# The adapters of the conditional down projection moved into the free rows of its last input tile

### Which function is being tuned?

```python
def lora_add(base, inp, A, B):
    Ab = A[layer_idx][lora_indices]
    Bb = B[layer_idx][lora_indices]
    t = jnp.einsum('bri,bni->bnr', Ab, inp)
    return base + jnp.einsum('bor,bnr->bno', Bb, t) * SCALE
gate = lora_add(jnp.einsum('bnh,fh->bnf', x, W_gate), x, A_gate, B_gate)
up = lora_add(jnp.einsum('bnh,fh->bnf', x, W_up), x, A_up, B_up)
act = jax.nn.silu(gate) * up
down = lora_add(jnp.einsum('bnf,hf->bnh', act, W_down), act, A_down, B_down)
```

### Which lines change?

The 32 free rows of the last input tile hold the adapters: rows 96 to 127 of that tile of `act_hi` and `act_lo` take the high and low parts of t. As the factors differ for each pair of samples, the 96 rows of weights are copied once per pair: `filled_hi` and `filled_lo` (128 rows, 4 pairs, 512 columns) hold in rows 0 to 95 the same weights four times, in rows 96 to 127 each pair's factors. ScalarE writes the high copies and VectorE the low ones, 96x512 elements for each output block; the ordinary split of the weights now covers four tiles (512 columns) instead of five. Per block and token half TensorE runs 12 products of 512 columns and 6 of 256, where it ran 15 and 2. The factors are split once instead of twice, and ScalarE moves the low factors into place. A weight buffer is loaded again only once the low copies out of it are made as well. Apart from this, the load of the indices is issued by SyncE as its third transfer instead of by ScalarE as its first.

```diff
--- before.py
+++ after.py
@@ -237,7 +237,10 @@
                                                       for n, name in enumerate(("m2_copy", "diff", "part_sum", "up0", "gate0", "gate1")))
-        b_down = place("b_down", [P, PAIRS, H], F32R, at["act_hi"] + 20 * KB)
+        filled_hi = place("filled_hi", [P, PAIRS, H], F32R, at["act_hi"] + 20 * KB)
+        filled_lo = place("filled_lo", [P, PAIRS, H], F32R, at["t"])
@@ -312,6 +315,7 @@
         b1_hi_done, b1_ready = sem("b1_hi_done"), sem("b1_ready")
+        tail_hi_done, tail_done, filled_rows = sem("tail_hi_done"), sem("tail_done"), sem("filled_rows")
         b1_copied = [sem(f"b1_copied{n}") for n in range(2)]
@@ -361,15 +365,15 @@
-        def k_rows(ph, k):
-            return F0_TAIL if ph.name == "cond down b" and k == k_count(ph) - 1 else P
+        def full_columns(ph):
+            return columns(ph) - P * (ph.name == "cond down b")
@@ -402,9 +406,20 @@
-        def piece_rows(p):
-            return (b_rows, piece_cols(p)) if p < NKD else (b_down, slice((p - NKD) * BP, (p - NKD + 1) * BP))
+        def down_cols(p):
+            return slice((p - NKD) * BP, (p - NKD + 1) * BP)
+        tail_rows = slice(0, F0_TAIL)
+        def tail_weights(ph, o):
+            return w_raw[tail_rows, (ph.s0 + o) % 2, full_columns(ph):columns(ph)].rearrange("p (a n) -> p a n", a=1).to_broadcast([F0_TAIL, PAIRS, P])
+        def out_cols(o):
+            return slice(o * P, (o + 1) * P)
@@ -655,6 +670,8 @@
                 n = columns(ph)
+                if ph.name == "cond down b" and 2 * i + jj > 1:
+                    sp.wait_ge(tail_done, 2 * i + jj - 1)
                 if ph.kind == "gate_up":
@@ -679,12 +696,16 @@
                     sp.wait_ge(w_ready, here.before)
+                    if ph.part == 0 and here.before < ph.t0:
+                        sp.wait_ge(tail_done, here.before - named["cond down b"].t0 + 1)
                 if here.slot == 2:
-            for item in start:
+            for n, item in enumerate(start):
+                if n == 2:
+                    sp.dma_start(ids0[:, :], d["ids0"]).then_inc(ids_in[0], 16)
                 if item[0] == "w":
@@ -757,7 +778,7 @@
                         if ph.name == "cond down b" and o == 1:
-                            sp.wait_ge(b_first_done, NBP)
+                            sp.wait_ge(b_first_done, NKD)
                             sp.wait_ge(b_ready, NBP)
@@ -949,12 +970,15 @@
-                s, n = slot(ph, jj, i), slice(0, columns(ph))
+                s, n = slot(ph, jj, i), slice(0, full_columns(ph))
                 if ph.prep == "split":
                 nc.scalar.activation(w_hi[:, s, n], w_raw[:, s, n], ACT.Copy).then_inc(w_hi_done, 1)
+                if ph.name == "cond down b":
+                    o = 2 * i + jj
+                    nc.scalar.activation(filled_hi[tail_rows, :, out_cols(o)], tail_weights(ph, o), ACT.Copy).then_inc(tail_hi_done, 1)
@@ -968,7 +992,10 @@
                 raw = b_raw[quarter(3), :, cols]
-                rows, to = piece_rows(p)
+                if p >= NKD:
+                    nc.scalar.activation(filled_hi[quarter(3), :, down_cols(p)], raw, ACT.Copy).then_inc(b_hi_done, 1)
+                    return
+                rows, to = b_rows, cols
                 nc.scalar.activation(b_hi[quarter(3), p % 2, :, 0:n], raw, ACT.Copy).then_inc(b_hi_done, 1)
@@ -988,14 +1015,21 @@
+            def low_factors_to_place():
+                act.wait_ge(b_ready, NBP)
+                for p in range(NKD, NBP):
+                    last = nc.scalar.activation(filled_lo[quarter(3), :, down_cols(p)], b_hi[quarter(3), p % 2, :, :].bitcast(F32), ACT.Copy)
+                last.then_inc(filled_rows, 1)
                     for pair in (2 * c, 2 * c + 1):
-                        for row in (0, 1):
-                            last = nc.scalar.activation(t_rows[quarter(row), 0, pair_tokens(pair)], gated[quarter(pair), 0, 0:PT], ACT.Copy)
+                        last = nc.scalar.activation(act_hi[quarter(3), NKD - CUT - 1, pair_tokens(pair)], gated[quarter(pair), 0, 0:PT], ACT.Copy)
                     last.then_inc(t_hi_rows, 1)
@@ -1218,6 +1252,7 @@
                 if ph.name == "cond down b":
+                    low_factors_to_place()
                     hi_of_t_down()
@@ -1228,7 +1263,6 @@
-            act.dma_start(ids0[:, :], d["ids0"]).then_inc(ids_in[0], 16)
             act.wait_ge(warm_zero, 1)
@@ -1395,15 +1429,23 @@
-                s, n = slot(ph, jj, i), slice(0, columns(ph))
+                s, n = slot(ph, jj, i), slice(0, full_columns(ph))
                 dve.wait_ge(w_hi_done, ph.t0 + 2 * i + jj)
+            def tail_lo(ph, o):
+                dve.wait_ge(tail_hi_done, o + 1)
+                lo(filled_lo[tail_rows, :, out_cols(o)], tail_weights(ph, o), filled_hi[tail_rows, :, out_cols(o)]).then_inc(tail_done, 1)
                 raw, hi = b_raw[quarter(3), :, cols], b_hi[quarter(3), p % 2, :, 0:cols.stop - cols.start]
-                rows, to = piece_rows(p)
+                if p >= NKD:
+                    lo(hi, raw, filled_hi[quarter(3), :, down_cols(p)]).then_inc(b_ready, 1)
+                    return
+                rows, to = b_rows, cols
                 if by_copy(p):
@@ -1426,8 +1468,7 @@
                     for pair in (2 * c, 2 * c + 1):
-                        for row in (2, 3):
-                            last = lo(t_rows[quarter(row), 0, pair_tokens(pair)], gated[quarter(pair), 0, 0:PT], t_hi[quarter(pair), 0, 0:PT])
+                        last = lo(act_lo[quarter(3), NKD - CUT - 1, pair_tokens(pair)], gated[quarter(pair), 0, 0:PT], t_hi[quarter(pair), 0, 0:PT])
                     last.then_inc(t_lo_rows_done, 1)
@@ -1781,6 +1822,7 @@
                     lo_of_t_down()
+                    dve.wait_ge(filled_rows, 1)
                     first_weights(named["ffn0 gate/up a"])
@@ -1855,11 +1897,17 @@
                         tile_lo(ph, 0, 1)
+                        if ph.name == "cond down b":
+                            dve.wait_ge(up_ready, CH * NKD)
+                            for oo in range(2):
+                                tail_lo(ph, oo)
                         small_t(ph)
                         tile_lo(ph, o // 2 + 1, o % 2)
+                        if ph.name == "cond down b":
+                            tail_lo(ph, o + 2)
                     if ph.name == "cond1" and o == 0:
@@ -2182,7 +2230,7 @@
                 g0 = ph.g0 - CH * k_count(ph)
-                ks = range(k_count(ph))
+                ks = range(full_columns(ph) // P)
@@ -2194,7 +2242,7 @@
                 return sums(down_bank(ph, o, c), P, s, 0, ks, lambda k, r: hi[0:r, k, chunk(c)],
-                            lambda k, r: lo[0:r, k, chunk(c)], rows=lambda k: k_rows(ph, k), before=input_ready,
+                            lambda k, r: lo[0:r, k, chunk(c)], before=input_ready,
                             stop=not has_adapters(ph))
@@ -2204,11 +2252,18 @@
                     return adapters(down_bank(ph, o, c), P, b1_rows, o * P, 0, c)
-                pe.wait_ge(b_first_done, NBP)
-                pe.wait_ge(b_ready, NBP)
+                pe.wait_ge(tail_done, o + 1)
+                pe.wait_ge(filled_rows, 1)
+                pe.wait_ge(act_ready, CH * (NKD - 1) + c + 1)
                 pe.wait_ge(t_hi_rows, CH + c + 1)
                 pe.wait_ge(t_lo_rows_done, CH + c + 1)
-                return adapters(down_bank(ph, o, c), P, b_down, o * P, 0, c)
+                for half in range(2):
+                    pair, to = 2 * c + half, down_bank(ph, o, c)[:, pair_tokens(half)]
+                    hi, lo = (x[:, NKD - CUT - 1, pair_tokens(pair)] for x in (act_hi, act_lo))
+                    nc.tensor.matmul(to, filled_hi[:, pair, out_cols(o)], hi, start=False, stop=False)
+                    nc.tensor.matmul(to, filled_hi[:, pair, out_cols(o)], lo, start=False, stop=False)
+                    last = nc.tensor.matmul(to, filled_lo[:, pair, out_cols(o)], hi, start=False, stop=half == 1)
+                return last
```

### What did one profiled run look like?

How to read it: one execution, slowest core, us unless ns; L and a number is a source line. 1 busy time by engine, 2 the same in 40 slices (tenths; PEclk the granted TensorE clock), 3 DMA queues, 4 the chain that set the end, 5 groups by cost and what they waited for, 6 DMA issues and landing times.

```text
span 623.9 us, 8106 instructions
## 1 busy us (share of the span) xinstructions
PE 616.0 (99%) x2950; PEld 500.2 (80%) x2950; DVE 448.5 (72%) x546; ACT 316.0 (51%) x418; POOL 243.6 (39%) x194
## 2 busy tenths in 40 slices
PE   8999999999999999999999999999999999999997
PEld 6788788787868887788878888888788888788885
DVE  4585464544548999885347887645779998999987
ACT  5675525344534444543013454334657887478860
POOL 4650010000000006862024667530004889958896
PEclk9999999999999999999999999999999999999999
DMA  8750023101021111411202101152222221322103
GB/s 259 190 142 26 26 64 103 46 31 45 21 72 42 64 34 35 169 59 58 65 11 95 36 34 37 61 108 68 81 71 99 64 81 41 102 68 84 68 1 136
DMA packets 24826, 45.19 MB, mean 72 GB/s; under 512 B 10132, under 2 KB 12404, under 8 KB 24724
## 3 DMA queue, kind: packets, MB, share of 16 engines
q1 hardware_dynamic: 22482, 40.97, 21.5%
q0 software_dynamic: 2016, 3.19, 1.9%
q10 hardware_dynamic: 290, 0.52, 0.2%
HBM read 40.74 MB, written 2.10 MB: 69 GB/s over the span
## 4 chain that ended last, share of the span: by engine, by line
PE 94%; DVE 3%; issue 1%; DMA 1%; ACT 0%; DVEq 0%; SPq 0%
PE ps_down L1949 8%; PE ps_down L1950 7%; PE ps_down L1951 7%; PE ps_up L1949 4%; PE ps_up L1950 4%; PE ps_up L1951 4%; PE ps_gate L1949 3%; PE ps_gate L2080 3%; PE ps_gate L1950 3%; PE ps_gate L2136 3%; PE ps_m L2136 3%; PE ps_gate L1951 3%; PE ps_gate L2137 3%; PE ps_m L2137 3%; PE ps_up L2136 3%; PE ps_down L2136 3%
## 5 line engine op out<-in xcount | busy, mean ns | idle before, releaser
L844 POOL TENSOR_TENSOR act_lo<-up,act_hi 128x512 fp32r<-128x512 f32 x14 | 18.2, 1297 | 176.6 <-ACT act_hi L1130 176.6
L1949 PE MATMUL ps_down<-act_hi,w_hi 128*128 128x512 f32 (+1 forms) x180 | 70.6, 392 | 0.0
L1950 PE MATMUL ps_down<-act_lo,w_hi 128*128 128x512 f32 (+1 forms) x180 | 70.2, 390 | 0.0
L1951 PE MATMUL ps_down<-act_hi,w_lo 128*128 128x512 f32 (+1 forms) x180 | 70.1, 389 | 0.0
L885 POOL TENSOR_TENSOR up_sum<-up_sum,up_more 128x1024 f32<-128x1024 f32 x14 | 33.7, 2409 | 62.4 <-DVE up_more L1499 62.4
L1371 DVE TENSOR_TENSOR w_lo<-w_raw,w_hi 128x512 fp32r<-128x512 f32 (+4 forms) x41 | 39.7, 969 | 13.9 <-ACT w_hi L957 10.0
L957 ACT ACTIVATE w_hi<-w_raw 128x1024 fp32r<-128x1024 f32 (+4 forms) x30 | 27.0, 899 | 44.7 <-PE ps_down L1951 18.2
L1949 PEld LDWEIGHTS ps_down<-act_hi,w_hi 128*128 128x128 f32 (+1 forms) x180 | 33.8, 188 | 7.2 <-issue 0.4
L1951 PEld LDWEIGHTS ps_down<-act_hi,w_lo 128*128 128x128 f32 (+1 forms) x180 | 33.8, 188 | 7.2
L1950 PEld LDWEIGHTS ps_down<-act_lo,w_hi 128*128 128x128 f32 (+1 forms) x180 | 33.8, 188 | 6.6
L1499 DVE SCALAR_TENSOR_TENSOR gate_sum<-ps_up,s_group,gate_sum 128x1024 f32<-128x1024 f32 x28 | 35.8, 1280 | 4.0 <-PE ps_up L2137 4.0
(11 more groups left out here) (302 smaller groups left out, 1795.1 us busy)
## 6 DMA issues: line engine op xcount, KB each, us to landing
w_int<-in_ffn_gu SPq DMA_DIRECT2D x14, 512.0 KB, 3.5
w_raw<-in_cond_gu SPq DMA_DIRECT2D x9, 512.0 KB, 3.8
w_raw<-in_ffn_gu SPq DMA_DIRECT2D x9, 512.0 KB, 3.5
w_raw<-in_ffn_dn SPq DMA_DIRECT2D x8, 448.0 KB, 3.2
w_int<-in_ffn_dn SPq DMA_DIRECT2D x8, 448.0 KB, 3.1
xp<-in_x SPq DMA_DIRECT2D x8, 256.0 KB, 6.0
w_raw_third<-in_ffn_gu SPq DMA_DIRECT2D x4, 512.0 KB, 3.5
xp<-in_x SPq DMA_DIRECT2D x1, 2048.0 KB, 9.6
```

What stands on the lines that cost most here:

```text
L1949: nc.tensor.matmul(ps[0:m, :], w_hi[0:r, s, cols], rhs_hi(k, r), start=start and n == 0, stop=False)
L1950: nc.tensor.matmul(ps[0:m, :], w_hi[0:r, s, cols], rhs_lo(k, r), start=False, stop=False)
L1951: last = nc.tensor.matmul(ps[0:m, :], w_lo[0:r, s, cols], rhs_hi(k, r), start=False, stop=stop and n == len(ks) - 1)
```

### How fast was the old version?

| | |
|---|---|
| median of 3 runs | 625.4 us (624.34 to 627.48) |
| the profiled execution: its time, its span | 625.48 us, 623.9 us |
| TensorE (PE) busy | 616.0 us, 99% |
| VectorE (DVE) busy | 448.5 us, 72% |
| ScalarE (ACT) busy | 316.0 us, 51% |
| GpSimd (POOL) busy | 243.6 us, 39% |
| waits of PE for others, all | 1.7 us for DVE warm, 1.4 us for DVE h_lo |
| granted TensorE clock | 1.0 |

### What happened to the run time?

| | before | after |
|---|---|---|
| median of 21 runs | 625.68 us (623.97 to 628.91) | 623.64 us (623.13 to 626.81) |
| profiled execution: time, span | 625.48 us, 623.9 us | 623.50 us, 621.7 us |
| first product of the input stage | 7.96 us | 6.94 us |
| cond down b: first product, first product of the next stage | 182.55, 213.67 us | 182.09, 211.46 us |
| from there to the end of the span | 410.2 us | 410.2 us |

What follows compares the result with a forecast made beforehand. The prediction took TensorE to bound the kernel: 625.4 us, minus 1.76 us in the second conditional down stage, plus 0.3 us for the indices, about 624.0 us; range 622.6 to 625.9 us.

Steps and rivals of the forecast that it cites:

- TensorE bounds the kernel: Whole kernel: TensorE busy 616.0 of 623.9 us, waiting for other engines only in the first microseconds.
- Six products of 256 columns cost 0.705 us in place of 0.925 us, eight times 0.22 us: Second conditional down stage, last input tile and adapters per output block and token half: 1.76 us less in all.
- VectorE's and ScalarE's added passes stay off the path: Second conditional down stage: VectorE, net +0.5 us, keeps up with TensorE; ScalarE's two added copies fit its idle time.
- the load behind it: Weight load following VectorE's third-tile passes, awaited until 199.42 us before; those passes were expected about 2 us earlier.
- The feared chain: After 199.42 us: third tile's pass delays the load 0.69 us, fourth's adds 0.56 us, TensorE waits; end near 626.5 us.
- The indices' new place costs 0.3 us: Kernel start: indices take one SyncE issue slot between input loads, delaying first weights; about 0.3 us on the path.
- a wait of 0.20 us: Kernel start, at 10.79 us: TensorE was taken to wait for the second half of the first weights.
- The sum: Whole kernel: 625.4 - 1.76 + 0.3, about 624.0 us, within half a per cent.

### Why was the prediction right or wrong?

The main cause of the measured 2.0 us is TensorE's shorter run of products in the second conditional down stage: 29.37 us instead of 31.12 us, 29.37 us again in four profiled executions with the adapters moved and the indices left with ScalarE (in two of them some of GpSimd's loads were held back), and 31.29 us with a fourth product per pair that gave TensorE its columns back and left the other engines as they were. It is the larger part in the profiled pair, 1.75 us of 2.2 us of span. In the medians it is not much larger than the other part, the place of the indices' load: with that alone the kernel took 624.74 us, 0.96 us less than the kernel before beside it (625.70 us; the interval just includes no change), and the whole change, in another set of runs, took 1.1 us less than that. Two things, told below, account for most of the 0.6 us between 1.75 us and 1.1 us.

- **TensorE bounds the kernel.** Right. In the profiled pair it waited for no engine between the first microseconds and the end, and the 1.75 us stayed gone: from the next stage's first product to the end of the span both kernels took 410.2 us.
- **Six products of 256 columns cost 0.705 us in place of 0.925 us, eight times 0.22 us.** Right for the stage: 1.76 us forecast, 1.75 us measured. The forecast took it that the kernel would gain as much. But every profiled kernel with the move that had not already waited for a copy lost 0.32 to 0.36 us against the kernel before between 29 and 42 us, over the conditional adapters' first products (without the move nothing was lost there), and the time outside the span grew by some 0.25 us. Taken off 1.75 us, this leaves about 1.15 us as an estimate, near the 1.1 us between the medians. The cause of either loss is open.
- **VectorE's and ScalarE's added passes stay off the path.** Right. VectorE's saving came ahead of its additions, so that its first product for the next stage started 2.6 us earlier (196.79 instead of 199.42 us; 2.2 us counted from the start of the stage), where about 2 us were forecast for the load behind it. The forecast left out that the factors are split once: before, VectorE made two low passes for each of their two pieces, 1.22 us each, ahead of the stage, between 159 and 175 us. Its busy time over the span fell from 448.5 to 445.9 us. The feared chain, a late load and then a packed VectorE that TensorE waits for, did not come about. ScalarE's work fitted with 0.1 us to spare: it ended at 186.09 us, the masked sums were ready at 186.19 us.
- **The indices' new place costs 0.3 us.** Wrong, and this is the step that failed: it took SyncE's issue slot for the whole effect. It also took a wait of 0.20 us for TensorE's that was a weight load's, behind which the next product came only 0.04 us later. The indices landed later, so GpSimd's first gathers started at 5.55 us instead of 3.73 us. In the profiled pair the input tiles then landed 5.2 us after their issue (median) instead of 6.0 us, the second half of the first weights was split at 8.93 us instead of 10.04 us, and the stage began 0.46 us earlier. That pair alone proves little: in two profiled executions with the early gathers the first product also started at 6.95 us, and in one with SyncE's indices and the fourth product the stage began 0.30 us later than before. With the indices' place changed alone the kernel took 624.74 us, ratio 0.9981 (0.9960 to 1.0001), and no time of 12 was over 626 us; of the kernel before 24 of 55 were, in the runs beside the experiments. A later start of the gathers is enough for the effect, without the change of queue or ScalarE's earlier table load: with the adapters moved, the indices left on ScalarE and only the gathers held back, to 6.74 us, the kernel took 623.30 us, all nine times within 622.89 to 624.32 us.
- **What lay behind the spread** was not in the forecast at all. With the adapters moved and the indices left on ScalarE, the stage was 1.75 us shorter and yet the 24 times had a median of 625.9 us, as the kernel before had beside them (625.8 us of 55). In the first profiled execution of that kernel the second of three copies of the conditional factors within the chip's on-chip memory took 4.9 us to land while GpSimd's loads of the next net's factors were under way, TensorE waited 2.49 us for it, and then ran at a granted clock of 0.57 for 4 us. With those loads held back the copies took 3.1 us at most, TensorE waited for none, and the kernel took 624.17 us, none of 12 times over 626 us. The Trainium skill, "DMA: Bandwidth & Descriptors", section "Queues, rings and completion order", says that each DMA engine takes turns between the queues that have work for it; the later landing beside another queue's loads agrees with it. In both profiled executions of that kernel TensorE first waited for an input tile's low part (0.9 us and 0.3 us), and the second copy was issued after the first of those loads; in the six profiled executions of the other kernels it was issued before it and landed within 3.4 us. So early gathers, late input tiles, a late copy and this wait fit together as a chain, but no run shows it link by link. It isn't the only way to a late copy either: with the gathers held back TensorE waited 0.8 us for a copy that landed before those loads began.
- **The sum.** 624.0 us against 623.64 us. Part of the closeness is luck: the sum set out from a median of 3 runs, 625.4 us, where 21 gave 625.68 us. The forecast change was 1.46 us less, the measured one 2.04 us less, and the 0.3 us for the indices had the wrong sign. The parts of the profiled pair: -1.75 us in the stage, -0.46 us ahead of it, together -2.2 us of span. The time fell by 1.98 us in that pair. The difference between time and span is 1.9 us on average in each kernel with the move and its three products per pair, after included, 1.82 us with the fourth product and 1.65 us in those without the move; what takes the difference isn't shown by the traces, as it lies outside the span.

Open is whether, and why, the late start is more frequent with the move alone than in the kernel before, whose order of work is the same up to 159 us: 18 of 24 times were over 624.25 us, where 24 of 55 of the kernel before were over 626.0 us, the same bound plus 1.75 us. With the 0.25 us outside the span allowed for, it is 16 of 24 over 624.5 us, which chance could still give. And with the indices in SyncE's queue and the fourth product one of 12 executions still took 630.2 us and one 627.3 us, so the indices' place seems to make the late start rarer (none of 12 times by itself, 1 of 21 with the whole change over 626 us) and doesn't exclude it.

### What carries over to other kernels?

Where TensorE is the bound, fill a short input tile's free rows with the small product that otherwise runs by itself, and price it by columns from start to start: 512 fewer columns per output tile and half were 0.22 us. Then check that the kernel's time gets it all: of the 1.75 us in the stage about 1.1 us reached the medians. Price a moved transfer by what its landing sets off (here gathers that compete with input tiles), not by its issue slot. And look at the spread of the times, not only at the median: a wait that happens in some executions can cost its length and then the lower clock's as well, and can hide a saving that every trace shows.

### What did the runs show of the hardware that was not expected?

A wait of 2.49 us was followed by a granted clock of 0.57 from 38 to 42 us, and the two cost 4.2 us together. In another execution of the same kernel TensorE waited 1.21 us and 0.66 us for such copies and the granted clock of 35 to 60 us stayed at 1.00. Three copies of 256 KB within on-chip memory landed after 2.9 to 3.1 us with GpSimd's loads held back, and after 3.0 to 7.4 us where all sixteen of these 36 KB loads were issued before the last copy landed.
